# Row loads in half stripes, an earlier load of the features, a projection and filling matmuls in other places of a four-layer graph network

### Which function is being tuned?

```python
# layer 0: symmetric, gated and normalised adjacency
Ws = 0.5 * (W + jnp.swapaxes(W, -1, -2))
K = Ws * jax.nn.sigmoid(U @ U.T)[None]
d = jax.lax.rsqrt(jnp.maximum(K.sum(axis=-1), EPS))
x = _layernorm(x + w_scale * einsum('bnm,bmc->bnc', K * d[:, :, None] * d[:, None, :], x))
# layer 1: three times relu(adj @ (h @ W + b)), then (h @ Wout + bout) * mask
# layer 2: einsum('bmn,bmo->bno', adj, x @ weight) + bias
# layer 3: ((adj @ x) + x) @ weight + bias, row-normalised, batch-normalised over all graphs,
#          masked, relu
```

### What was edited?

The features get a buffer of their own (`x0`, the memory of `y`), and their load is issued ahead of the graph's first stripe. Row blocks come as half stripes of 1,024 columns into two slots by the parity of the stripe (the second slot is the memory of `ht`); the columns wait as before for the transposes, the rows for the use two stripes earlier. Layer 3's last evacuation goes to `tmp` in place of the upper half of `ht`, and its projection runs between the two products of K's last two stripes. Two sets of filling matmuls, whose results are not used, stand behind the projections of layers 0 and 2. The sigmoid table is loaded ahead of the last step of layer 2's norm on ScalarE in place of after it, and ScalarE's `stats` goes ahead of the store of y.

```diff
+        x0 = y
-        HT3 = KP * W
+        def row_slot(s):
+            return ht[:, :] if s else row_ring[:, :, :].rearrange("p q w -> p (q w)")
...
+            def row_half(b, i, s, g):
+                sp.dma_start(row_slot(s)[:, g * 2 * W:(g + 1) * 2 * W],
+                             adj[bass.ds(b, 1), bass.ds(i * P, P), g * 2 * W:(g + 1) * 2 * W]
+                             .rearrange("a p c -> p (a c)")).then_inc(row_in[s * KP + g], 16)
+
+            def blocks(b, i, s, rows_wait=True):
+                n = b * T + i
                 for q in range(Q):
-                    for free, count in col_free:
-                        sp.wait_ge(free[q], count)
-                    sp.dma_start(col_ring[:, q, :, :], ...)
-                    for free, count in row_free:
-                        sp.wait_ge(free[q], count)
-                    sp.dma_start(row_ring[:, q, :], row_block(b, i, q)).then_inc(row_in[q], 16)
+                    sp.wait_ge(turned[q], n + OPEN)
+                    col_block(b, i, q)
+                    if q % 2 == 0:
+                        if rows_wait:
+                            for k in (q, q + 1):
+                                sp.wait_ge(row_used[k], n - 1 + OPEN)
+                        row_half(b, i, s, q // 2)
...
             with sp.Fori(0, B) as b:
+                sp.wait_ge(y_out, (b + 1) * 16)
+                sp.dma_start(x0[:, :], x_in[bass.ds(b, 1), :, :].rearrange("a p n -> p (a n)")).then_inc(x_in_done, 16)
                 sp.wait_ge(l2_used, b * T - RING + 2 + OPEN_L2)
-                blocks(b, 0, [], [])
-                blocks(b, 1, [(turned, b * T + 1 + OPEN)], [(row_used, b * T + 1 + OPEN)])
-                sp.wait_ge(x3_out, (b + 1) * 16)
-                sp.wait_ge(x_lo, b * 4 + OPEN)
-                sp.dma_start(x[:, :], x_in[bass.ds(b, 1), :, :].rearrange("a p n -> p (a n)")).then_inc(x_in_done, 16)
-                with sp.Fori(2, T) as i:
-                    blocks(b, i, [(turned, b * T + i + OPEN)], [(row_used, b * T + i + OPEN)])
+                for q in range(Q):
+                    col_block(b, 0, q)
+                    if q % 2 == 0:
+                        row_half(b, 0, 0, q // 2)
+                sp.wait_ge(proj, b * 2 * EPI + OPEN)
+                sp.wait_ge(u_step, W0_STEP - 1)
+                blocks(b, 1, 1, rows_wait=False)
+                with sp.Fori(1, TP) as jj:
+                    for s in range(2):
+                        blocks(b, jj * 2 + s, s)
...
+            def fill(home, count):
+                for n in range(count):
+                    nc.tensor.matmul(acc[:, home, :], ident16[:, :], at[:, 0, 0, 0:W], start=True, stop=True)
...
             def layers_0_to_2(b, with_y=False):
                 k_pair(n + T - 2, 0, 1)
+                if with_y:
+                    project_halves(3, b - 1, l3ws)
                 for q in range(KP):
                     k_pair(n + T - 1, 1, q, last=True)
                 pe.wait_ge(at_lo[3], (b + 1) * T + OPEN)
                 project_halves(0, b, fold)
-                if with_y:
-                    project_halves(3, b - 1, l3ws)
+                fill(0, 10)
...
                 project_halves(2, b, l2ws)
+                fill(0, 12)
...
             def layers_0_to_2(b, with_stats=False):
                 if with_stats:
-                    nc.scalar.activation(warm[:, :], ones[:, 0:1], ACT.Sigmoid)
                     head(b, 0, 0)
...
                 if with_stats:
+                    stats(b - 1)
                     y_store(b - 1)
-                    stats(b - 1)
...
                 root_both(b, 2)
+                nc.scalar.activation(warm[:, :], ones[:, 0:1], ACT.Sigmoid)
                 for h in range(2):
                     x_high(b, 2, h)
...
-                dve.wait_ge(row_in[q], (n + 1) * 16)
+                dve.wait_ge(row_in[s * KP + q // 2], (b * TP + jj + 1) * 16)
...
-                nc.vector.tensor_tensor(k, row_ring[:, q, :], turn[:, q % 2, :], ALU.add).then_inc(row_used[q], 1)
+                nc.vector.tensor_tensor(k, row_slot(s)[:, q * W:(q + 1) * W], turn[:, q % 2, :], ALU.add).then_inc(row_used[q], 1)
```

More of the change, by code:

```diff
@@ L108, in build @@
         rstd = sb("rstd", [P, 2, T])
-        rounded = (y[:, :].bitcast(BF16), gate[:, :, :].rearrange("p a w -> p (a w)").bitcast(BF16))
+        rounded = (x[:, :].bitcast(BF16), gate[:, :, :].rearrange("p a w -> p (a w)").bitcast(BF16))
         y_mean = v[:, 0, :]
@@ L299, in _, with col_block @@
         def _(sp):
-            def blocks(b, i, col_free, row_free):
-                for q in range(Q):
-                    for free, count in col_free:
-                        sp.wait_ge(free[q], count)
-                    sp.dma_start(col_ring[:, q, :, :],
-                                 adj[bass.ds(b, 1), q * W:(q + 1) * W, bass.ds(i * P, P)]
-                                 .rearrange("a (t p) c -> p (a t) c", p=P)).then_inc(col_in[q], 16)
-                    for free, count in row_free:
-                        sp.wait_ge(free[q], count)
-                    sp.dma_start(row_ring[:, q, :], row_block(b, i, q)).then_inc(row_in[q], 16)
-            def row_block(b, i, q):
-                return adj[bass.ds(b, 1), bass.ds(i * P, P), q * W:(q + 1) * W].rearrange("a p c -> p (a c)")
+            def col_block(b, i, q):
+                sp.dma_start(col_ring[:, q, :, :],
+                             adj[bass.ds(b, 1), q * W:(q + 1) * W, bass.ds(i * P, P)]
+                             .rearrange("a (t p) c -> p (a t) c", p=P)).then_inc(col_in[q], 16)
+            def row_half(b, i, s, g):
[4 more added lines that the diff above has]
+                n = b * T + i
+                for q in range(Q):
+                    sp.wait_ge(turned[q], n + OPEN)
[5 more added lines that the diff above has]
+                        row_half(b, i, s, q // 2)
             for dst, src in ((ident, ident_in), (w1s, w1), (w2s, w2), (wouts, wout), (mask, mask_in)):
@@ L351, in _ @@
             xf = at[:, 0, 8:16, :].rearrange("p a n -> p (a n)").bitcast(F32)
-            sp.wait_ge(y_out, 16 * (B + 1))
+            sp.wait_ge(y_out, 16 * (B + 2))
             sp.wait_ge(x3_out, 16 * (B + 1))
@@ L398, in project_halves @@
             def project_halves(e, b, weights):
-                base = HT3 if e == 3 else 0
+                src = tmp if e == 3 else ht
                 for q in range(KP):
@@ L405, in project_halves @@
                             rows_ = slice(g * C, (g + 1) * C)
-                            a = base + q * W + t * P
+                            a = q * W + t * P
                             home = groups[:, g * KP + q, t, :] if e == 0 else natural(e, g)[:, q * TQ + t, :]
-                            mm = nc.tensor.matmul(home, ht[rows_, a:a + P], weights[rows_, :],
+                            mm = nc.tensor.matmul(home, src[rows_, a:a + P], weights[rows_, :],
                                                   start=True, stop=True)
@@ L625, in layers_0_to_2 @@
                 project_halves(2, b, l2ws)
-            start_at_one(pe, *turned)
+                fill(0, 12)
+            start_at_one(pe, *turned, proj)
             pe.sem_inc(l2_used, OPEN_L2)
@@ L726, in evacuate @@
                     act.wait_ge(at_used, (b + 2) * T)
-                to, home = (HT3, KP + c) if e == 3 else (0, c)
-                nc.scalar.activation(ht[:, to + c * W:to + (c + 1) * W], acc[:, home, :], ACT.Copy).then_inc(evac, 1)
+                dst, home = (tmp, KP + c) if e == 3 else (ht, c)
+                nc.scalar.activation(dst[:, c * W:(c + 1) * W], acc[:, home, :], ACT.Copy).then_inc(evac, 1)
             def rectify(b, k, m):
@@ L818, in _ @@
             act.sem_inc(x3_out, 16)
-            act.sem_inc(y_out, 16)
+            act.sem_inc(y_out, 32)
             act.dma_start(pick[:, :], pick_in).then_inc(u_in, 16)
@@ L902, in mean_x @@
                 dve.wait_ge(x_in_done, (b + 1) * 16)
-                nc.vector.tensor_reduce(mean[:, :], x[:, :].rearrange("p (t c) -> p t c", c=C), AX.X, ALU.add)\
+                nc.vector.tensor_reduce(mean[:, :], x0[:, :].rearrange("p (t c) -> p t c", c=C), AX.X, ALU.add)\
                   .then_inc(cent_sum, 1)
@@ L917, in scaled @@
                         u = slice(lo // TQ, hi // TQ)
-                        dve.wait_ge(proj, b * 2 * EPI + h + 1)
+                        dve.wait_ge(proj, b * 2 * EPI + h + 1 + OPEN)
                         nc.vector.tensor_tensor(piece(tmp, (lo, hi)).rearrange("p (u t c) -> p u t c", t=TQ, c=C),
@@ L923, in scaled @@
                     elif e == 1:
-                        dve.wait_ge(proj, b * 2 * EPI + 2 * e + h + 1)
+                        dve.wait_ge(proj, b * 2 * EPI + 2 * e + h + 1 + OPEN)
                         m = mask[:, bass.ds(b * T + h * HALF, HALF)].unsqueeze(2).broadcast_to([P, HALF, C])
@@ L932, in summed @@
                     else:
-                        dve.wait_ge(proj, (b + 1) * 2 * EPI)
```

(11 more changed lines are left out.)

### What did one profiled run look like?

One profiled execution on the slowest core, in us unless ns is written; L12 is line 12 of the kernel. 1 busy time (PEld: TensorE's weight loads), 2 busy tenths in 40 slices (PEclk: granted clock), 3 DMA queues, 4 the chain that ended last, 5 costly groups with the idle time before them and its releaser, 6 DMA issues.

```text
span 2516.0 us, 42822 instructions
## 1 busy us (share of the span) xinstructions
PE 2143.7 (85%) x12514; PEld 998.6 (40%) x12612; DVE 1310.1 (52%) x2629; ACT 945.4 (38%) x1956; POOL 607.5 (24%) x596
## 2 busy tenths in 40 slices
PE   4889889997989979998889979899799988999710
PEld 2344343452445434443334524454344433345300
DVE  6950188323972159521893139811595218932179
ACT  5830077112751047410682127510474107711001
POOL 2410044101440024200351014400242003410055
PEclk9999999998999989899899999899998999999955
DMA  8920689008950379206890089603892068900531
GB/s 216 305 86 17 255 264 284 9 34 295 307 185 26 149 255 305 95 26 237 253 287 34 17 305 304 195 21 129 275 307 98 26 246 261 295 11 34 209 142 67
DMA packets 372583, 431.57 MB, mean 172 GB/s; under 512 B 21106, under 2 KB 284276, under 8 KB 355956
## 3 DMA queue, kind: packets, MB, share of 16 engines
q1 hardware_dynamic: 369760, 420.33, 50.6%
q10 hardware_dynamic: 2708, 9.44, 1.2%
HBM read 417.11 MB, written 12.58 MB: 171 GB/s over the span
## 4 chain that ended last, share of the span: by engine, by line
PE 68%; DMA 12%; DVE 7%; issue 6%; ACT 3%; POOL 2%; SPq 1%; ACTq 0%; POOLq 0%; DVEq 0%
PE acc L476 14%; PE acc L438 9%; PE acc L439 9%; PE acc L440 9%; PE side L375 8%; PE acc L386 8%; DMA pair<-adj 6%; DMA col_ring<-adj 6%; PE acc L493 4%; PE side L428 2%; PE side L378 2%; PE side L408 1%; ACT gate L661 1%; PE side L393 1%; PE side L417 1%
## 5 line engine op out<-in xcount | busy, mean ns | idle before, releaser
L1272 POOL TENSOR_TENSOR pair<-pair,gate 128x512 f32<-128x512 f32 x256 | 326.3, 1275 | 747.4 <-DVE pair L874 719.1
L375 PE MATMUL side<-ident,col_ring 128*128 128x128 f32 x2048 | 342.3, 291 | 114.3 <-DVE at L875 33.0
L476 PE MATMUL acc<-at,xs 128*64 128x512 f16 x3072 | 401.9, 403 | 39.2 <-DVE xs L981 29.8
L874 DVE TENSOR_TENSOR pair<-row_ring,side 128x512 f32<-128x512 f32 x512 | 350.6, 685 | 81.0 <-ACT at L658 50.6
L438 PE MATMUL acc<-at,pair 128*128 128x512 f16 (+1 forms) x1024 | 388.3, 379 | 0.0
L439 PE MATMUL acc<-at,pair 128*128 128x512 f16 (+1 forms) x1024 | 388.1, 379 | 0.0
L440 PE MATMUL acc<-at,pair 128*128 128x512 f16 (+1 forms) x1024 | 388.1, 379 | 0.0
L658 ACT ACTIVATE at<-side 128x512 f32 (+1 forms) x512 | 305.9, 598 | 205.4 <-PE side L375 188.1
L375 PEld LDWEIGHTS side<-ident,col_ring 128*128 128x128 f32 x2048 | 220.3, 143 | 402.7 <-issue 191.9
L875 DVE TENSOR_TENSOR at<-side,at 128x512 f32 (+1 forms) x512 | 349.2, 682 | 0.0
L386 PE MATMUL acc<-pair,v 128*64 128x512 f32 x1024 | 283.7, 640 | 40.8 <-POOL v L1285 34.1
(11 more groups left out here) (144 smaller groups left out, 1955.7 us busy)
## 6 DMA issues: line engine op xcount, KB each, us to landing
col_ring<-adj SPq DMA_DIRECT2D x512, 256.0 KB, 4.7
row_ring<-adj SPq DMA_DIRECT2D x512, 256.0 KB, 4.6
pair<-adj SPq DMA_DIRECT2D x64, 1024.0 KB, 7.8
row_ring<-adj SPq DMA_DIRECT2D x32, 1024.0 KB, 6.4
col_ring<-adj SPq DMA_DIRECT2D x32, 1024.0 KB, 6.9
x<-x_in SPq DMA_DIRECT2D x8, 512.0 KB, 5.4
x_all<-x ACTq DMA_DIRECT2D x8, 512.0 KB, 3.4
y_all<-y ACTq DMA_DIRECT2D x8, 512.0 KB, 2.6
```

The source lines that it names most:

```text
L375: mm = nc.tensor.transpose(turn[:, q % 2, t * P:(t + 1) * P], col_ring[:, q, t, :], ident[:, :])
L476: mm = nc.tensor.matmul(acc[g * C:(g + 1) * C, home, :], xs[:, i, part_ * C:(part_ + 1) * C], at[:, h, i, c:c + W], start=(first and n == ...
L874: nc.vector.tensor_tensor(k, row_ring[:, q, :], turn[:, q % 2, :], ALU.add).then_inc(row_used[q], 1)
L1272: nc.gpsimd.tensor_tensor(k, k, gate[:, 0, :], ALU.mult).then_inc(k_done[q], 1)
```

### How long did it take before?

| what | value |
|---|---|
| time, median of 3 | 2515.99 us (2515.06 to 2519.88) |
| the profiled execution, time | 2517.85 us |
| the profiled execution, span | 2516.0 us |
| TensorE matmul busy | 2143.7 us, 85% |
| VectorE busy | 1310.1 us, 52% |
| ScalarE busy | 945.4 us, 38% |
| GpSimd busy | 607.5 us, 24% |
| mean granted TensorE clock | 0.943 of full |
| DMA, mean over the span | 172 GB/s |

### What happened to the run time?

Faster: a run takes 1.6% less time than it did.

The changed kernel takes 2475.16 us (median of 4 executions, 2470.44 to 2476.85), the kernel before 2515.52 us on the same chip (2511.7 to 2519.88). The ratio is 0.9836, with a 95% interval of 0.9815 to 0.9857: 40 us faster. The profiled execution has a span of 2475.0 us beside 2516.0 us, and the mean granted TensorE clock rose from 0.943 to 0.965.

A forecast was written before the change was run, and what follows sets the result against it. VectorE, with DMA engines full, was taken to hold each graph's first 120 of about 295 us, then TensorE with its waits and lowered clock. Terms 10 + 12 + 5 = 27 us faster gave 2489 us, between 2466 and 2511.

The forecast's parts named there:

- The features' load moves to where nothing waits for it: Load of the features on SyncE's queue: moved to where nothing waits for it, with no term in the sum.
- The projection in the gap before K's last product, 10 us: TensorE's wait for v: layer 3's projection keeps the clock up, 1.4 us in each of seven graphs, 10 us.
- The filling matmuls behind the fold projection: The projection's old place: new matmuls fill the same time, so 2.54 us of idle and slow start stay; no gain.
- Filling matmuls and the earlier sigmoid table at the graph's end, 10 to 18 us: Graph's end: idle 5.13 to some 3 us, table load out of ScalarE's way; 1.3, perhaps 2.5 us per graph.
- Rows in half stripes, 5 us: Building of K: earlier rows unblock the issue of column blocks; 0 to 1 us per graph, 5 us in all.
- The way to a slower time that was named: Building of K: 512 KB row loads delay columns 0.2 us on each of 128 stripes, clock not held; 2540 us.

### Why was the prediction right, and where its terms were wrong?

The time was forecast at 2489 us, 27 us faster; it came to 2475.16 us, 40 us faster, inside the range. The direction was right, but of the terms two were right, one was far too large, and two were put at nothing that made more than half of the gain. The sum came as near as it did because the misses offset each other in part: 23.3 us were not counted, and 9.4 us too many were.

*The main cause, and the step that failed: "The features' load moves to where nothing waits for it".* The prediction took it that nothing had waited for this load before either, and gave it no term. Before, GpSimd's v waited for the features 19.6 us in seven graphs, because their load stood in SyncE's order behind row loads that wait for VectorE. TensorE in turn idled 1.7 to 2.8 us for v in each of these graphs, ahead of the transposes that VectorE needs next, and in three of them its clock was down (0.59 to 0.63) over the next 4 us. The second and third stripes of K took 134.0 us in the eight graphs and take 117.2 us now: 16.8 of the 41 us between the two spans, the largest part. Of that 14.0 us lie in the seven graphs, and 2.8 us in the first, where TensorE had waited for column blocks instead. With the features' load alone put back, these stripes took 118.9 us; with the rows alone put back, 117.9 us; with both put back, 138.4 us, and v waited 20.7 us again. So either part of the change is enough, and the cause is the one queue: a load that is needed soon stood behind loads that wait. Its row was in the view of waits of before, on GpSimd; the prediction weighs only TensorE's waits for v and for column blocks.

*The projection in the gap before K's last product, 10 us: right in mechanism, and in size partly by luck.* The forecast was 1.4 us in each of seven graphs, for this product alone, and the whole stage gave 11.0 us. In these graphs the product gave only 5.7 us: in two of them it had run at full clock before (1.94 us behind 2.64 us of idle), and in three it had taken 2.77 to 2.86 us. Another 5.2 us came from the fold projection behind it, which was not counted; in three graphs of before it had also run at half clock (3.68 us in place of 2.00). With the projection put back (and the old rows) the stage took 47.1 us; with nine matmuls of no use in the gap it took 39.4 us, so what counted was that TensorE had work, not which. The Trainium skill, page "TensorE: Matmul & The Clock Gate", Part 1, says that the array runs at 1.2 GHz when it has been idle and at 2.4 GHz when it has been busy. The traces agree: 0.56 of full clock behind 2.13 us of idle and 1.00 behind 0.18 us.

*The filling matmuls behind the fold projection, put at nothing because they "fill the same time" as the projection that stood there: wrong.* Filling matmuls, 2.33 us of them, left 2.07 us of idle where there had been 2.54 us, and in five of eight graphs the products behind them ran at full clock: 20.55 us to the first matmul with W0 in place of 21.7 to 22.1 us. Together 6.5 us; without the filling matmuls this stage took 175.5 us in place of 167.8 us. Whether the half microsecond less of idle or the kind of work ahead of it decided is not shown.

*Filling matmuls and the earlier sigmoid table at the graph's end, 10 to 18 us: far too large.* The passage gave 2.6 us in seven graphs. At the first passage the idle time fell from 5.13 to 3.40 us, as forecast, but the clock behind it was still down (0.52), and the twelve matmuls took 2.77 us as before. Only in one of the seven passages did they run near full speed, 1.49 us, and that one alone gave 2.3 of the 2.6 us. Without the filling matmuls the passage was 86.1 us in place of 85.3 us; over all traces with these matmuls it was 82.0 to 85.9 us. The table load was indeed taken off ScalarE's way, but its first copy had waited for TensorE even before, 1.48 us after that load, so it gained nothing that can be seen.

*Rows in half stripes, 5 us: about right in sum, not in place.* The fourth to sixteenth stripes gave 4.0 us, 2.7 us of it in the first graph, and not 0 to 1 us in each. What was forecast to give it did: TensorE's waits for column blocks while K is built fell from 23.5 to 14.3 us (in the first graph from 13.6 to 3.4 us, in the other seven not at all), and with the rows alone put back they were 30.6 us and these stripes took 704.4 us in place of 695.1 us. So the rows bear rather more, 9 us, beside the rest of the change. The way to a slower time that was named, column blocks landing later behind the large row loads, did not come.

*What stays open.* With the features or the rows put back alone, the time ratio to before was 0.990, and for the whole change 0.9836, with intervals that do not overlap; that would be some 15 to 17 us for each part. Their traces account for far less, with spans only 2.3 and 5.6 us above that of the changed kernel. These profiled executions were among the fastest of their kernels, the whole change was timed in another set of executions, and those of one kernel differ by up to 25 us. So I take the stages from the traces, and the size of each part in the median time stays open.

### What carries over to other kernels?

Read the waits of every engine, not only those of the busiest one: a load that a mostly idle engine waits for held the chain here (GpSimd, 24% busy), and the first thing to look at is what stands ahead of such a load in its queue and waits. A gap before a short product cost twice, once as idle time and again as a slow clock behind it. Work that was due anyway and matmuls of no use filled it alike. A fill paid where the clock then held (7.7 us over eight graphs behind the fold projection) and hardly where it did not (0.8 us at the graph's end), so look at the granted clock behind the gap, in every graph, and not at the gap's length alone.

### What did the runs show of the hardware?

The granted clock of TensorE was lower behind some short gaps and not behind others of the same length. The two levels in the rows are 1.00 (2.4 GHz) and 0.50 (1.2 GHz); values between are means over a stretch. Behind 0.18 and 0.70 us of idle it was 1.00. Behind 2.07 us the products ran at full clock in five of eight graphs and more slowly in the others. Behind 2.13 us it was 0.56 in the graph shown, and 2.39 us did not lower it in another graph of the same run, where the last product took 1.94 us. Behind 3.40 us it was 0.52, and behind 4.33 us 0.63 over the next 5.5 us.

Before K's last product, with work in the gap, 0 to 0.96 us of idle were left, and the product took 1.94 us in 41 of 42 graphs (six kernels, seven graphs each); in the one left, with rows and features put back, it took 3.61 us behind 0.93 us. Without work in the gap (before, and with rows and projection put back), behind 2.13 to 2.88 us, it took 1.94 us in 4 of 14.

A few matmuls within a gap did not always part it in two: at the changed kernel's third passage 2.57 us of idle, about 1 us of transposes and one product, and 0.60 us of idle left twelve matmuls at 2.66 us, where the passage before, with 1.67 and 1.64 us of idle, had them at 1.49 us. This is probably much of why executions of one kernel differ by several microseconds. With the features late, for one, the two at a mean clock of 0.966 took 2479 us and the three at 0.960 to 0.963 took 2487 to 2490 us.
